# Reordering the first stage of a graph-attention kernel: rows on two queues, split products, Newton steps in a row, masks moved

## The chip, the cores and the metric

The kernel runs on one core of one Trainium2 chip. The metric is the device time of one execution in microseconds (us). Engine names: PE is the matrix engine (TensorE), PEld its weight loads, DVE the vector engine, ACT the scalar engine, POOL the GpSimd engine, SP the sync engine, which only issues DMAs here.

## What is computed

The reference, cut to what matters (8192 nodes, 256 features, softmax over the neighbours of each node):

```python
h = maximum(layernorm(x), 0.0)               # rows of x, eps 1e-5
H = h @ W_fc + b_fc
s_src = H @ w_att[:d]
s_dst = H @ w_att[d:]
scores = s_src[:, None] + s_dst[None, :] + b_att
scores = where(adj > 0, scores, -1e9)        # adj is int32, 8192 x 8192
alpha = softmax(scores, axis=1)
out = x + alpha @ H
```

In a softmax over a row the source term cancels, so the kernel needs only e = exp(s_dst - max), the 0/1 mask of the adjacency matrix, and one large product: mask @ (e * H), whose extra columns give the denominators.

## The kernel before, in words

**The H stage.** The 8192 rows of x lie in `g_ext`, 64 tiles of 128 rows, and are worked in 16 groups of 4 tiles (`NG`, `GT`). A group g passes through these steps, and each step is an engine's:

- DVE `group_statistics(g)` (L605): four BN_STATS (L580) and four aggregations (L583) give mean and variance. It waits for the group's DMA.
- ACT `deviation(g)` (L472): the square root of the variance, L474.
- DVE `newton_step(g, 0..4)` (L585): reciprocal L590, then four tiny steps (L593, L596, L599, L602) that refine 1/std and make `neg_mean`. With `newton_of=` each of the five is slipped between the statistics of a later group.
- `centre(g)`: tiles 0 and 1 on DVE (L628), tiles 2 and 3 on ACT (L479), into `y`, a buffer of two groups that the trace calls `late`.
- PE `turn(g)` (L347): eight transposes (L352) into `turn_acc`.
- ACT `turned_y(g)` (L482): two copies with the ReLU to `y_t` (L486), each followed by a read of its sum.
- PE `times_w(g)` (L355): for each of four tiles n two fp32 matmuls by `w_ext` (L360), each of which the trace records twice, so that a group has 16 records. `w_ext` is the weight matrix and two columns that DVE `weights()` (L631, four products at L636) fills.
- ACT `stored_g(g, m)` (L488): two tiles back to `g_ext` (L490).

PE takes them in the order turn(g+1), times_w(g). Two groups stand ahead of its loop; between them and the loop is a product for the norms (L373), which needs `squares()` of DVE. ACT has a loop `group(g)` (L507) with turned_y(g+1), deviation(g+3), centre(g+2) and stored_g(g) in turn. SP issues all loads of x, ACT the loads of the weights.

**Masks.** The adjacency is loaded by POOL in row tiles of 128 x 8192 as bf16 (`raw`, four slots), from the moment that the last group of x has landed. Per row tile DVE makes four masks (L683, `make_mask`) and four block transposes (L688, `transpose_mask`). `first_masks(j)` numbers these steps for the first three row tiles: j = 0 to 3 the masks of tile 0, 4 to 7 its transposes, 8 to 11 the masks of tile 1, and so on to 23. The tables `STATS_BEFORE` and `EARLY_STEPS` say which statistics and how many such steps DVE does in group g; in groups without statistics (9, 13, 14, 15) a mask step stands between each two Newton steps, ahead of the centring.

**The join and the main part.** When all of H is stored, DVE and PE find the maximum, ACT the exponentials, and each tile t of H is split in a high and a low fp16 part: `high_part` on ACT (L542), `low_part` on DVE (L760), which counts `lo_dve`. The main part is 64 row tiles x 64 tiles t x two products (L397 low, L400 high). The first three row tiles are worked side by side, piece by piece (`PIECES`), as the parts of H appear: PE waits for `lo_dve` of a piece's end, and does the piece for rows 0 and 1; from the piece that ends at `JOIN` on also for row 2, which then starts at t = 0. The engines' instruction streams are written out by hand, in the order in which each engine runs them.

Of the kernel before, what the change touches and what calls it, by code (L numbers as in the profile page):

```python
# [24 lines left out]
ACT = mybir.ActivationFunctionType  # L25
# [6 lines left out]
D = 256  # L32
NT = N // P
# [7 lines left out]
GT = 4  # L41
NG = NT // GT
DC = GT // 2
# [17 lines left out]
JOIN = 16  # L61


STATS_BEFORE = {1: (2,), 2: (3,), 3: (4,), 4: (5,), 5: (6, 7), 6: (8,), 7: (9, 10), 8: (11, 12), 10: (13,), 11: (14,), 12: (15,)}
EARLY_STEPS = [0] * 9 + [3, 2, 2, 2, 4, 4, 4]


LAST_PIECE = 12
PIECES = [(0, 2), (2, 4)] + [(t, t + 4) for t in range(4, NT - LAST_PIECE, 4)] + [(NT - LAST_PIECE, NT)]
# [3 lines left out]
RSTD_STEPS = 5  # L73
# [10 lines left out]
def build(nc, x, adj, w_fc, b_fc, w_att, b_att, scratch, out):  # L84
    with ExitStack() as ctx:
# [52 lines left out]
        g_ext = g_mem[:, SHIFT:]  # L138
# [121 lines left out]
        def _(sp):  # L260
            sp.dma_start(g_ext[:, 0:DC, 0:D], x_groups[0][:, 0:DC]).then_inc(x_first_in, 16)
            sp.dma_start(g_ext[:, DC:GT, 0:D], x_groups[0][:, DC:GT]).then_inc(x_in[0], 16)
# [79 lines left out]
        def _(pe):  # L342
# [12 lines left out]
            def times_w(g, k):  # L355
                pe.wait_ge(yt_ready, KH * (g + 1))
                for n in range(GT):
                    wait(pe, g_ready, GT * (g - 1) + n + 1 + (n + 1) % 2)
                    for h in range(KH):
                        mm = nc.tensor.matmul(g_acc[:, n, 0:NE], y_t[:, k, h, n * P:(n + 1) * P], w_ext[:, h],  # L360
                                              start=(h == 0), stop=(h == KH - 1))
                    mm.then_inc(g_psum, 1)

            turn(0, 0)
            pe.wait_ge(w_ready, 1)
            for g in range(2):
                turn(g + 1, (g + 1) % 2)
                times_w(g, g)
# [96 lines left out]
        def _(act):  # L465
            act.dma_start(w_ext[:, :, 0:D], w_fc.rearrange("(k p) d -> p k d", p=P)).then_inc(weights_in, 16)
            act.dma_start(wa_b[:], w_att.partition_broadcast(P)).then_inc(weights_in, 16)
            act.dma_start(b_all[:], b_fc.partition_broadcast(P)).then_inc(biases_in, 16)
            act.dma_start(shift_terms[:, 0:1], b_att.partition_broadcast(P)).then_inc(biases_in, 16)
            act.wait_ge(consts, 2)  # L470
# [22 lines left out]
            for n in range(DC, GT):  # L493
                centre(0, 0, n)
            deviation(1)
            turned_y(0, 0)
            for n in range(DC, GT):
                centre(1, 1, n)
            turned_y(1, 1)
            stored_g(0, 0)  # L500
# [74 lines left out]
        def _(dve):  # L575
# [120 lines left out]

            group_statistics(0)
            weights()
            for step in range(RSTD_STEPS):
                newton_step(0, step)  # L700
            centre(0)
            group_statistics(1)
            done = 0
            for g in range(1, NG):
                before = STATS_BEFORE.get(g, ())
                for k, later in enumerate(before):
                    group_statistics(later, newton_of=g if k == 0 else None)
                if not before:
                    for step in range(RSTD_STEPS):
                        newton_step(g, step)  # L710
                        if step < EARLY_STEPS[g]:
                            first_masks(done + step)
                centre(g)
                if g == 2:
                    squares()
                if g == 3:
                    shift()
                if g == 4:
                    largest_norm()
                if g == 8:  # L720
                    bound()
                if before:
                    for step in range(EARLY_STEPS[g]):
                        first_masks(done + step)
                done += EARLY_STEPS[g]
            mean_row()

# [152 lines left out]
```

## Time and profile before

| | us |
|---|---|
| Median of 3 runs | 1007.78 |
| Lowest and highest run | 1007.41, 1008.14 |
| The profiled execution | 1007.17 |
| Its span in the profile | 1005.4 |
| PE busy | 975.9 (97%) |
| DVE busy | 733.8 (73%) |
| ACT busy | 87.5 (9%) |
| Chain that ended last, on PE | 93% |
| of it L397 and L400 (main products) | 89% |

The profile is of one execution. Its span runs from the first to the last instruction. All starts below are us from the span's start. PE is nearly full over the whole span; the stretches in which it isn't lie in the first tenth. A granted clock of 1.00 is PE's full 2.4 GHz, 0.50 is 1.2 GHz.

### The profile page before, as it was taken

Reading aid. Unit: us, or ns where it says so; the run is one execution under the profiler, and the core shown is the slowest. Engines: PE = TensorE matmul, PEld = TensorE weight load, DVE = VectorE, ACT = ScalarE, POOL = GpSimd, SP = SyncE. Lnnn points to the kernel's source line nnn. Section 1 sums busy time; section 2 is a strip of 40 time slices with the busy share of each in tenths; the row PEclk is TensorE's granted clock in tenths of the full one; section 3 lists DMA queues with packets and bytes.
Section 4 is the critical chain, followed back from the end, with each engine's and each line's share of the span. In section 5 each row is a group of like instructions: output and inputs, shape, how many; then the busy total and the mean of one; then the engine's idle time right before and its main releaser. Section 6 shows DMA issues by size and latency. Waiting matters only on the chain.

```text
span 1005.4 us, 22164 instructions
## 1 busy us (share of the span) xinstructions
PE 975.9 (97%) x8587; PEld 868.2 (86%) x8587; DVE 733.8 (73%) x1367; ACT 87.5 (9%) x213; POOL 139.6 (14%) x262
## 2 busy tenths in 40 slices
PE   3998999999999999999999999999999999999997
PEld 2886888888888888888888888888888888888886
DVE  5995999987777876778777786767777777767611
ACT  3776800000000000000000000000000000000000
POOL 0310022121111111110111101111011111100000
PEclk9999999999999999999999999999999999999999
DMA  9997489999888898888888898888988889860000
GB/s 306 205 213 153 92 158 220 224 221 200 162 163 163 174 179 155 169 163 179 175 159 165 163 183 169 161 163 166 185 162 164 161 172 183 161 129 16 21 10 12
DMA packets 64486, 160.34 MB, mean 159 GB/s; under 512 B 6608, under 2 KB 31568, under 8 KB 64464
## 3 DMA queue, kind: packets, MB, share of 16 engines
q0 software_dynamic: 36864, 134.23, 69.8%
q1 hardware_dynamic: 26896, 25.18, 8.3%
q10 hardware_dynamic: 704, 0.66, 0.3%
q8 instruction: 11, 0.18, 0.1%
q14 instruction: 11, 0.09, 0.0%
HBM read 285.87 MB, written 8.39 MB: 293 GB/s over the span
## 4 chain that ended last, share of the span: by engine, by line
PE 93%; DVE 5%; issue 1%; ACT 1%; DMA 1%; ACTq 0%; SPq 0%; DVEq 0%
PE acc L400 45%; PE acc L397 44%; PE acc L360 3%; DVE stats L580 1%; PE turn_acc L352 1%; DVE turned L688 1%; DVE late L628 1%; DMA g_mem<-x 1%; DVE mask L683 0%; DVE g_mem L760 0%; DVE mean_var L583 0%; ACT late L479 0%; DVE rstd L590 0%; ACT L474 0%; ACT g_mem L490 0%
## 5 line engine op out<-in xcount | busy, mean ns | idle before, releaser
L400 PE MATMUL acc<-g_mem,turned 128*128 128x258 f16 x4096 | 895.6, 273 | 1.5 <-DVE g_mem L760 1.5
L397 PE MATMUL acc<-g_mem,turned 128*128 128x256 f16 x4096 | 895.5, 273 | 1.5 <-DVE g_mem L760 1.5
L400 PEld LDWEIGHTS acc<-g_mem,turned 128*128 128x128 fp8e4 x4096 | 401.4, 98 | 50.9 <-DVE g_mem L756 1.9
L397 PEld LDWEIGHTS acc<-g_mem,turned 128*128 128x128 fp8e4 x4096 | 401.6, 98 | 49.0 <-DVE g_mem L760 1.7
L683 DVE TENSOR_SCALAR mask<-raw 128x2048 fp8e4<-128x2048 bf16 x256 | 294.9, 1213 | 0.0
L688 DVE STREAM_TRANSPOSE turned<-mask 128x512 int32<-128x512 int32 x256 | 246.5, 1020 | 0.0
L246 POOL DMA_DIRECT2D raw<-adj x256 | 138.9, 544 | 745.9 <-DVE mask L683 671.6
L768 DVE COPY e_sums<-acc 128x2 f32<-128x2 f32 x64 | 10.1, 158 | 232.7 <-PE acc L400 232.7
L360 PE MATMUL acc<-w_ext,y_t 128*128 128x258 f32 x256 | 59.2, 385 | 0.0
L360 PEld LDWEIGHTS acc<-w_ext,y_t 128*128 128x128 f32 x256 | 48.2, 193 | 6.7
L352 PE MATMUL turn_acc<-ident,late 128*128 128x128 f32 x128 | 18.5, 293 | 18.6 <-ACT late L479 15.8
L352 PEld LDWEIGHTS turn_acc<-ident,late 128*128 128x128 f32 x128 | 15.8, 151 | 21.6 <-issue 18.0
L780 DVE SCALAR_TENSOR_TENSOR late<-acc,rden,late 128x256 f32<-128x256 f32 x64 | 31.0, 484 | 3.5
L777 DVE SCALAR_TENSOR_TENSOR late<-late,lonely 128x256 f32<-128x256 f32 x64 | 29.8, 466 | 0.0
L580 DVE BATCH_NORM_STATS2 stats<-g_mem 128x6 f32<-128x256 f32 x64 | 25.0, 398 | 4.9 <-DMA g_mem<-x 4.9
L766 DVE TENSOR_TENSOR late<-late,b_all 128x256 f32<-128x256 f32 x64 | 26.9, 420 | 0.0
L542 ACT ACTIVATE g_mem<-g_mem,es (+1 forms) x64 | 26.3, 495 | 3.9 <-DVE g_mem L760 3.5
L760 DVE SCALAR_TENSOR_TENSOR g_mem<-g_mem,es (+1 forms) x64 | 25.7, 475 | 0.0
L490 ACT ACTIVATE g_mem<-acc 128x516 f32 (+1 forms) x32 | 19.2, 599 | 15.3 <-PE acc L360 15.1
L479 ACT ACTIVATE late<-g_mem,neg_mean,rstd 128x256 f32 (+1 forms) x32 | 18.7, 594 | 6.1 <-DVE neg_mean L602 6.0
L486 ACT ACTIVATE y_t<-turn_acc 128x512 f32<-128x512 f32 x32 | 18.8, 594 | 3.7 <-PE turn_acc L352 3.7
L773 DVE TENSOR_SCALAR den<-den,inv_bound 128x1 f32<-128x1 f32 x64 | 13.7, 214 | 2.3
(61 smaller groups left out, 97.1 us busy)
## 6 DMA issues: line engine op xcount, KB each, us to landing
raw<-adj POOLq DMA_DIRECT2D x256, 512.0 KB, 9.2
late<-x SPq DMA_DIRECT2D x64, 128.0 KB, 7.6
out<-late SPq DMA_DIRECT2D x64, 128.0 KB, 6.9
g_mem<-x SPq DMA_DIRECT2D x15, 512.0 KB, 8.7
g_mem<-x SPq DMA_DIRECT2D x2, 256.0 KB, 4.7
w_ext<-L_gnn_W_fc ACTq DMA_DIRECT2D x1, 256.0 KB, 4.4
wa_b<-L_gnn_w_att ACTq DMA_DIRECT2D x1, 256.0 KB, 5.2
b_all<-L_gnn_b_fc ACTq DMA_DIRECT2D x1, 128.0 KB, 6.7
```

Of the source, the lines that this page charges most:

```text
L246: nc.gpsimd.dma_start(raw[q * QP:(q + 1) * QP, F * slot:F * (slot + 1)], adj_quarters[i, q]).then_inc(raw_in[slot], 16)
L352: mm = nc.tensor.transpose(turn_acc[:, h, n * P:(n + 1) * P], y[:, k, n, h * P:(h + 1) * P], ident[:])
L360: mm = nc.tensor.matmul(g_acc[:, n, 0:NE], y_t[:, k, h, n * P:(n + 1) * P], w_ext[:, h], start=(h == 0), stop=(h == KH - 1))
L397: return nc.tensor.matmul(acc[:, bank, 0:D], turned_t, low[:, t], start=False, stop=False)
L400: return nc.tensor.matmul(acc[:, bank, 0:D + 2], turned_t, high_e[:, t], start=(t == 0), stop=(t == NT - 1))
L542: nc.scalar.activation(high[:, t], g_ext[:, t, 0:D], ACT.Copy, scale=es[:, bass.ds(t, 1)]).then_inc(hi_ready, 1)
L580: nc.vector.bn_stats(stats[:, n], g_ext[:, GT * g + n, 0:D]).then_inc(stats_done, 1)
L683: nc.vector.tensor_scalar(mask[:, f], raw[:, F * slot + f], 0.0, None, ALU.is_gt, saturate=False).then_inc(masked, 1)
L688: nc.vector.transpose(turned[:, slot, :, f], words[:, f]).then_inc(transposed, 1)
L766: nc.vector.tensor_tensor(shifted, x_res[:, n], b_all[:], ALU.add).then_inc(epi_step, 1)
L777: nc.vector.scalar_tensor_tensor(base, g_mean, lonely[:, 0:1], shifted, ALU.mult, ALU.add).then_inc(epi_step, 1)
L780: nc.vector.scalar_tensor_tensor(y_out[:, n], acc[:, n, 0:D], rden[:, 0:1], base, ALU.mult, ALU.add).then_inc(out_ready, 1)
```

## The change

It touches the H stage and the first pieces of the main part. Nothing is added to what is computed. Line numbers after the change are 1 to 9 higher than before.

- **Loads:** the second half of group 0 (tiles 2 and 3) is issued as ACT's first DMA instead of SP's second. ACT's weight loads come one place later, SP's groups 1 to 15 one place earlier.
- **ACT's table** for the square root is loaded by hand right behind ACT's DMAs.
- **PE:** `times_w` of groups 0 and 1 is split in halves of two tiles: first half, the next group's turn, second half.
- **ACT:** turned_y(0) now stands ahead of deviation(1), and stored_g(0, 0) ahead of turned_y(1).
- **DVE's start:** Newton steps and centring of group 0 come ahead of `weights()`; group 1's Newton steps and centring come right behind its own statistics, and group 2's statistics behind those.
- **DVE's groups:** the statistics of group 13 move from group 10 to 9, of 14 from 11 to 10, of 15 from 12 to 11. Where a group has no statistics (12 to 15) the five Newton steps stand in a row, and all mask steps come behind the centring. The numbers of mask steps in groups 9 to 15 are 3, 1, 2, 3, 3, 3, 5 instead of 3, 2, 2, 2, 4, 4, 4, and three more stand behind `mean_row`, ahead of the wait for the last stored tile.
- **First pieces:** the piece (0, 2) is cut into (0, 1) and (1, 2), and `JOIN` is 8 instead of 16.

```diff
--- before.py
+++ after.py
@@ -58,15 +58,16 @@
 RING = 4
 UNROLL = 8
 FIRST_ROWS = 3
-JOIN = 16
-
-
-STATS_BEFORE = {1: (2,), 2: (3,), 3: (4,), 4: (5,), 5: (6, 7), 6: (8,), 7: (9, 10), 8: (11, 12), 10: (13,), 11: (14,), 12: (15,)}
-EARLY_STEPS = [0] * 9 + [3, 2, 2, 2, 4, 4, 4]
+JOIN = 8
+
+
+STATS_AHEAD = {2: (3,), 3: (4,), 4: (5,), 5: (6, 7), 6: (8,), 7: (9, 10), 8: (11, 12), 9: (13,), 10: (14,), 11: (15,)}
+EARLY_STEPS = {9: 3, 10: 1, 11: 2, 12: 3, 13: 3, 14: 3, 15: 5}
+LAST_STEPS = 3
 
 
 LAST_PIECE = 12
-PIECES = [(0, 2), (2, 4)] + [(t, t + 4) for t in range(4, NT - LAST_PIECE, 4)] + [(NT - LAST_PIECE, NT)]
+PIECES = [(0, 1), (1, 2), (2, 4)] + [(t, t + 4) for t in range(4, NT - LAST_PIECE, 4)] + [(NT - LAST_PIECE, NT)]
 SHIFT = 8
 TOP = 32768.0
 TINY = 1e-20
@@ -259,7 +260,6 @@
         @block.sync
         def _(sp):
             sp.dma_start(g_ext[:, 0:DC, 0:D], x_groups[0][:, 0:DC]).then_inc(x_first_in, 16)
-            sp.dma_start(g_ext[:, DC:GT, 0:D], x_groups[0][:, DC:GT]).then_inc(x_in[0], 16)
             for g in range(1, NG):
                 sp.dma_start(g_ext[:, GT * g:GT * (g + 1), 0:D], x_groups[g]).then_inc(x_in[g], 16)
 
@@ -352,9 +352,9 @@
                         mm = nc.tensor.transpose(turn_acc[:, h, n * P:(n + 1) * P], y[:, k, n, h * P:(h + 1) * P], ident[:])
                     mm.then_inc(yt_psum, 1)
 
-            def times_w(g, k):
+            def times_w(g, k, first=0, end=GT):
                 pe.wait_ge(yt_ready, KH * (g + 1))
-                for n in range(GT):
+                for n in range(first, end):
                     wait(pe, g_ready, GT * (g - 1) + n + 1 + (n + 1) % 2)
                     for h in range(KH):
                         mm = nc.tensor.matmul(g_acc[:, n, 0:NE], y_t[:, k, h, n * P:(n + 1) * P], w_ext[:, h],
@@ -363,9 +363,11 @@
 
             turn(0, 0)
             pe.wait_ge(w_ready, 1)
+
             for g in range(2):
-                turn(g + 1, (g + 1) % 2)
-                times_w(g, g)
+                times_w(g, g, end=GT // 2)
+                turn(g + 1, 1 - g)
+                times_w(g, g, first=GT // 2)
 
             pe.wait_ge(w_sq_ready, 1)
             pe.wait_ge(consts, 2)
@@ -463,10 +465,12 @@
 
         @block.scalar
         def _(act):
+            act.dma_start(g_ext[:, DC:GT, 0:D], x_groups[0][:, DC:GT]).then_inc(x_in[0], 16)
             act.dma_start(w_ext[:, :, 0:D], w_fc.rearrange("(k p) d -> p k d", p=P)).then_inc(weights_in, 16)
             act.dma_start(wa_b[:], w_att.partition_broadcast(P)).then_inc(weights_in, 16)
             act.dma_start(b_all[:], b_fc.partition_broadcast(P)).then_inc(biases_in, 16)
             act.dma_start(shift_terms[:, 0:1], b_att.partition_broadcast(P)).then_inc(biases_in, 16)
+            act.preload_act_table(ACT.Sqrt)
             act.wait_ge(consts, 2)
 
             def deviation(g):
@@ -492,12 +496,12 @@
             deviation(0)
             for n in range(DC, GT):
                 centre(0, 0, n)
+            turned_y(0, 0)
             deviation(1)
-            turned_y(0, 0)
             for n in range(DC, GT):
                 centre(1, 1, n)
+            stored_g(0, 0)
             turned_y(1, 1)
-            stored_g(0, 0)
             deviation(2)
             stored_g(0, 1)
             for n in range(DC, GT):
@@ -694,22 +698,25 @@
                 else:
                     transpose_mask(i, i, f)
 
+            def newton_all(g):
+                for step in range(RSTD_STEPS):
+                    newton_step(g, step)
+
             group_statistics(0)
+            newton_all(0)
+            centre(0)
             weights()
-            for step in range(RSTD_STEPS):
-                newton_step(0, step)
-            centre(0)
             group_statistics(1)
+            newton_all(1)
+            centre(1)
+            group_statistics(2)
             done = 0
-            for g in range(1, NG):
-                before = STATS_BEFORE.get(g, ())
-                for k, later in enumerate(before):
+            for g in range(2, NG):
+                ahead = STATS_AHEAD.get(g, ())
+                for k, later in enumerate(ahead):
                     group_statistics(later, newton_of=g if k == 0 else None)
-                if not before:
-                    for step in range(RSTD_STEPS):
-                        newton_step(g, step)
-                        if step < EARLY_STEPS[g]:
-                            first_masks(done + step)
+                if not ahead:
+                    newton_all(g)
                 centre(g)
                 if g == 2:
                     squares()
@@ -719,11 +726,13 @@
                     largest_norm()
                 if g == 8:
                     bound()
-                if before:
-                    for step in range(EARLY_STEPS[g]):
-                        first_masks(done + step)
-                done += EARLY_STEPS[g]
+                for j in range(done, done + EARLY_STEPS.get(g, 0)):
+                    first_masks(j)
+                done += EARLY_STEPS.get(g, 0)
             mean_row()
+            for j in range(done, done + LAST_STEPS):
+                first_masks(j)
+            done += LAST_STEPS
 
             dve.wait_ge(g_ready, NT)
             nc.vector.tensor_reduce(extremes[:, 0:1], g_ext[:, :, D], AX.X, ALU.max).then_inc(extremes_ready, 1)
```

**PE's start.** On PE, from its first instruction to its loop. `late` is the centred y, L352 a turn, L360 products by the weights, L373 (L375 after the change) the norms' product. Before:

```order
L341 UNCONDITIONAL_BRANCH
L352 MATMUL turn_acc<-ident,late 128x128 x16
L360 MATMUL acc<-w_ext,y_t 128x258 x8
L352 MATMUL turn_acc<-ident,late 128x128 x8
L360 MATMUL acc<-w_ext,y_t 128x258 x8
L373 MATMUL side_acc<-turned,ones_n 128x256 x2
```

and now:

```order
L352 MATMUL turn_acc<-ident,late 128x128 x8
L360 MATMUL acc<-w_ext,y_t 128x258 x4
L352 MATMUL turn_acc<-ident,late 128x128 x8
L360 MATMUL acc<-w_ext,y_t 128x258 x8
L352 MATMUL turn_acc<-ident,late 128x128 x8
L360 MATMUL acc<-w_ext,y_t 128x258 x4
L375 MATMUL side_acc<-turned,ones_n 128x256 x2
```

Four of group 0's products now stand between turn 0 and turn 1, and in front of turn 2 stand the rest of group 0 and half of group 1.

**DVE in group 15.** On DVE, from the centring of group 14 on. L590 (L594 after the change) is the first Newton step and needs ACT's deviation, L683 (L687) a mask, L688 (L692) a transpose, L628 (L632) the centring. Before:

```order
L628 TENSOR_SCALAR late<-g_mem,mean_var,rstd 128x256 x2
L590 RECIPROCAL rstd<-std 128x4
L683 TENSOR_SCALAR mask<-raw 128x2048
L593 SCALAR_TENSOR_TENSOR newton<-mean_var,rstd 128x4
L683 TENSOR_SCALAR mask<-raw 128x2048
L596 SCALAR_TENSOR_TENSOR newton<-newton,rstd 128x4
L683 TENSOR_SCALAR mask<-raw 128x2048
L599 SCALAR_TENSOR_TENSOR rstd<-newton,rstd 128x4
L688 STREAM_TRANSPOSE turned<-mask 128x16x32
L602 SCALAR_TENSOR_TENSOR neg_mean<-mean_var,rstd 128x2
L628 TENSOR_SCALAR late<-g_mem,mean_var,rstd 128x256 x2
L674 TENSOR_REDUCE y_sum<-y_sums 128x2
```

and now:

```order
L632 TENSOR_SCALAR late<-g_mem,mean_var,rstd 128x256 x2
L692 STREAM_TRANSPOSE turned<-mask 128x16x32 x3
L594 RECIPROCAL rstd<-std 128x4
L597 SCALAR_TENSOR_TENSOR newton<-mean_var,rstd 128x4
L600 SCALAR_TENSOR_TENSOR newton<-newton,rstd 128x4
L603 SCALAR_TENSOR_TENSOR rstd<-newton,rstd 128x4
L606 SCALAR_TENSOR_TENSOR neg_mean<-mean_var,rstd 128x2
L632 TENSOR_SCALAR late<-g_mem,mean_var,rstd 128x256 x2
L692 STREAM_TRANSPOSE turned<-mask 128x16x32
L687 TENSOR_SCALAR mask<-raw 128x2048 x4
L678 TENSOR_REDUCE y_sum<-y_sums 128x2
L681 TENSOR_SCALAR mean_rows<-ones_n,y_sum 128x128 x2
```

The mask steps of group 15 have left the Newton steps and stand behind the last centring.

**DVE behind the first low parts.** On DVE, from the exponentials' scaling on (L753 to L756, now L762 to L765). L760 (L769) is a low part. Before:

```order
L753 TENSOR_SCALAR es<-e,e_scale 128x64
L754 TENSOR_SCALAR g_mem<-e 128x64
L756 SCALAR_TENSOR_TENSOR g_mem<-e,g_mem 128x64
L760 SCALAR_TENSOR_TENSOR g_mem<-g_mem,es 128x256 x8
L688 STREAM_TRANSPOSE turned<-mask 128x16x32 x3
L255 TENSOR_LOAD direct
```

and now:

```order
L762 TENSOR_SCALAR es<-e,e_scale 128x64
L763 TENSOR_SCALAR g_mem<-e 128x64
L765 SCALAR_TENSOR_TENSOR g_mem<-e,g_mem 128x64
L769 SCALAR_TENSOR_TENSOR g_mem<-g_mem,es 128x256 x8
L692 STREAM_TRANSPOSE turned<-mask 128x16x32
L256 TENSOR_LOAD direct
```

One transpose instead of three stands between the eighth and the ninth low part.

## Rows read from the trace of the kernel before

**Rows 1.** The page's busy times, and PE's waits from 105 us to the end.

```profile
PE 975.9 (97%) x8587; PEld 868.2 (86%) x8587; DVE 733.8 (73%) x1367; ACT 87.5 (9%) x213; POOL 139.6 (14%) x262
...
PE acc L397 <- DVE g_mem L760: 1.5, 1, 1.5
```

**Rows 2.** Timeline 0 to 12 us: start, duration, engine, line, out<-in, [idle before <-releaser].

```profile
6.86 0.43 DVE L580 BATCH_NORM_STATS2 stats<-g_mem 128x6 f32<-128x256 f32 x1 [1.09 <-DMA g_mem<-x]
...
7.81 0.39 DVE L636 CUSTOM_DVE_ANT_0 turned<-w_ext,wa_b 128x256 f32<-128x256 f32 x1
7.98 1.28 ACT L474 ACT_TABLE_LOAD   x1 [7.98 <-DVE mean_var L583]
...
9.60 0.18 DVE L590 RECIPROCAL rstd<-std 128x4 f32<-128x4 f32 x1 [0.35 <-ACT std L474]
...
10.60 1.09 ACT L479 ACTIVATE late<-g_mem,neg_mean,rstd 128x256 f32<-128x256 f32 x2 [1.03 <-DVE neg_mean L602]
...
11.83 1.94 PE L352 MATMUL turn_acc<-ident,late 128*128 128x128 f32 x8 [11.83 <-ACT late L479]
```

**Rows 3.** The first loads: the half of group 0 issued at 1.41 us, and ACT's.

```profile
DMA to landing us min/median/max: 5.4/5.4/5.4
...
w_ext<-L_gnn_W_fc ACTq DMA_DIRECT2D x1, 256.0 KB, 4.4
...
b_all<-L_gnn_b_fc ACTq DMA_DIRECT2D x1, 128.0 KB, 6.7
```

**Rows 4.** Timeline 16 to 33 us.

```profile
16.29 1.94 PE L352 MATMUL turn_acc<-ident,late 128*128 128x128 f32 x8 [2.52 <-ACT late L479]
...
18.76 0.19 ACT L486 ACTIVATION_READ_ACCUMULATOR y_t<-turn_acc 128x1 f32 x1
...
21.79 0.18 DVE L590 RECIPROCAL rstd<-std 128x4 f32<-128x4 f32 x1 [5.83 <-ACT std L474]
...
24.69 1.07 PE L352 MATMUL turn_acc<-ident,late 128*128 128x128 f32 x8 [2.07 <-DVE late L628]
...
28.09 0.59 ACT L479 ACTIVATE late<-g_mem,neg_mean,rstd 128x256 f32<-128x256 f32 x1
...
29.94 1.04 PE L352 MATMUL turn_acc<-ident,late 128*128 128x128 f32 x8
```

**Rows 5.** Chain that ended last, 17 to 30 us: start, duration, piece.

```profile
18.23 2.65 PE acc L360 x8
```

**Rows 6.** Timeline of PE, 69 to 86 us.

```profile
69.21 1.03 PE L352 MATMUL turn_acc<-ident,late 128*128 128x128 f32 x8
...
75.15 1.09 PE L352 MATMUL turn_acc<-ident,late 128*128 128x128 f32 x8 [1.41 <-ACT late L479]
...
85.05 1.06 PE L352 MATMUL turn_acc<-ident,late 128*128 128x128 f32 x8 [0.78 <-issue]
```

**Rows 7.** Timeline of DVE, 49 to 94 us.

```profile
49.96 1.19 DVE L683 TENSOR_SCALAR mask<-raw 128x2048 fp8e4<-128x2048 bf16 x1
...
59.14 0.39 DVE L580 BATCH_NORM_STATS2 stats<-g_mem 128x6 f32<-128x256 f32 x1
...
61.73 1.98 DVE L688 STREAM_TRANSPOSE turned<-mask 128x512 int32<-128x512 int32 x2
...
93.82 0.27 DVE L729 TENSOR_REDUCE extremes<-g_mem 128x1 f32<-128x64 f32 x1 [6.11 <-ACT g_mem L490]
```

**Rows 8.** Timeline 97 to 106 us, DVE and PE.

```profile
97.50 3.28 DVE L760 SCALAR_TENSOR_TENSOR g_mem<-g_mem,es 128x256 f16<-128x256 f32 x8
...
98.48 0.37 PE L400 MATMUL acc<-g_mem,turned 128*128 128x258 f16 x1 [1.52 <-DVE g_mem L760]
...
100.69 2.93 DVE L688 STREAM_TRANSPOSE turned<-mask 128x512 int32<-128x512 int32 x3
...
105.23 0.28 PE L397 MATMUL acc<-g_mem,turned 128*128 128x256 f16 x1 [1.46 <-DVE g_mem L760]
```

**Rows 9.** Busy us of PE and PEld in a stretch, then the granted clock, DMA share, GB/s.

```profile
98.40:101.60 3.20, 3.12 (x15) 0.50 0.89 165
```

## The prediction, made before the change was timed

> **What bounds the kernel now.** I read the page first: PE is busy for 975.9 of 1005.4 us [rows 1]. From 105 us to the end PE waits for nobody; the only wait left is the one that ends at 105.23 [rows 1, 8]. So the main part is worth nothing to this change beyond its start. What can move is the time at which PE starts it, and that is set by the H stage. I call the start of turn g T(g). The timeline gives T(0) = 11.83, T(1) = 16.29, T(2) = 24.69, T(3) = 29.94 [rows 2, 4], T(12) = 69.21, T(13) = 75.15 and T(15) = 85.05 [rows 6]. The reader is to see two kinds of stretch in them. From T(3) to T(12) there are nine groups in 39.27 us, 4.36 us each, with no gap on PE: there PE is the bound. Before T(3) and behind T(12) it isn't: PE sits idle 11.83, 2.52 and 2.07 us before turns 0, 1 and 2, and 1.41 and 0.78 us before turns 13 and 15. Then comes the join, where PE has 1.46 us of idle time after 32 products [rows 8].
>
> **The start, T(0).** Path now: DVE is done with the first half of group 0 and sits idle 1.09 us until the second half lands at 6.86; 1.12 us later ACT has its variances, and loads its table for 1.28 us (7.98 to 9.26); 0.34 us later DVE starts the Newton steps at 9.60, and 2.23 us after that PE turns [rows 2].
> - The second half's place. It was issued second on SP at 1.41 and took 5.4 us; what stood first on ACT's queue, of the same 256 KB, was issued at 0.88 and took 4.4 us [rows 3], so landed at 5.28. The half takes that place, so I let it land by 5.77, when DVE is free. Bounds: as late as 6.86 (nothing gained) and no gain below 5.77.
> - The table load leaves the path: ACT's last DMA issue is over near 3.5 us (estimate: four issues were over at 2.9, and there is one more), and 1.28 us on top end before 5 us, while variances come at 6.89.
> - So Newton starts at 5.77 + 1.12 + 0.34 = 7.23, and T(0) = 7.23 + 2.23 = 9.46, 2.37 us sooner.
>
> The Trainium skill's page "DMA: Bandwidth & Descriptors" (section "Issuing engines are not separate DMA queues") speaks against the first item: DMAs of all issuers share the same 16 engines, and a second issuer saves only the issue time. Its result stands as the first rival below.
>
> **T(1).** Two paths meet. PE's: y_t(0) is complete 2.66 us after the turn's start (18.95 - 16.29) [rows 4], which gives 12.12, as deviation(1) no longer stands in front; 0.2 us of hand-over (estimate), then the first half of group 0's products, eight records that took 2.65 us at the slow pace of that stretch [rows 5]: 14.97. DVE's: centring ends at 7.23 + 1.0 + 0.65 = 8.9 (the wait of ACT for neg_mean shows the 1.0 [rows 2]); `weights()` needs wa_b, now third on ACT's queue, and what stood third landed at 1.94 + 6.7 = 8.64 [rows 3]; being twice as large it may come up to 1 us later (estimate). Four products of 0.39 us [rows 2] end at 10.5, group 1's statistics at 12.5 (2.59 us for a group with Newton and centring [rows 7], less 0.6), the Newton steps start at 12.8, and 2.23 us later PE can turn: 15.05. I take T(1) = 15.05, against 16.29. The Newton steps in a row save group 1 from the statistics that were interleaved.
>
> **T(2).** ACT used to reach deviation(2) only behind stored_g(0, 0), which waited for products that stood behind turn 1: DVE idled 5.83 us for it [rows 4]. Now y_t(1) is complete at 15.05 + 2.66 = 17.71, deviation takes 0.33 (as 9.26 to 9.60), and 2.90 us after the Newton start PE turned (21.79 to 24.69) [rows 4]. T(2) = 20.94. PE's own work gets there earlier or just later: 15.05 + 1.94 + 2.65 + 1.7 = 21.3 if only the second half of group 0 runs at the slow pace, 20.4 if neither does. This is the term that the pace decides; its bounds are 0.5 us less and 1.3 us more (all slow: 22.3).
>
> **T(3).** Behind turn 2 the order of ACT and DVE is the old one: ACT's last centring of group 3 ended 28.68 - 24.69 = 3.99 us after T(2) [rows 4], and 0.14 us go to the hand-over [rows 2]. PE's work up to T(3) took 5.25 us and is now half a group (about 1.7 us) shorter, 3.6 us, so it hides. T(3) = 20.94 + 4.13 = 25.07, **4.87 us sooner**. The later loads don't hold this up: SP's groups move one place forward, and DVE never waited for them from group 1 on (the row at 6.86 is the last such wait I find).
>
> **The late groups.** At 4.36 us per group from T(3), T(15) would be 29.94 + 52.36 = 82.30, and was 85.05: **2.75 us** lost to masks between Newton steps, which leave. Is DVE then fast enough? In the old kernel's time, DVE starts group 9 at 49.9. Up to the centring of group 15 it now has three groups with statistics (2.59 each [rows 7]), four without (1.0 + 0.65 each), 8 masks of at most 1.19 and 7 transposes of at most 0.98 [rows 7]: 49.9 + 7.8 + 6.6 + 9.5 + 6.9 = 80.7, against T(15) = 82.3. ACT wants neg_mean sooner: its second centring started 3.40 us after the turn before [rows 4], the first about 1.07 before that, so at T(14) + 2.33 = 80.27; DVE gives it at 80.0. The same sum for group 10 gives 58.0 against 58.5. Slack of 0.3 to 0.5 us, then, and it hides. The rest of the masks (9 steps of the first 24, of which 8 now stand ahead of the wait for the last store) fits: from T(15) to the end of that wait are 8.8 us (93.82 - 85.05) [rows 6, 7], and mean_row with 4 masks and 4 transposes is about 9.3 us from 80.7, over at 90 against 91. POOL's loads of row tiles 4 and 5 wait for masks 3 and 11, which come no later. The first mask comes at about 47.6; at 49.96 it found its tile landed without a wait [rows 7], so it may wait between nothing and 2.4 us. I take nothing; the rest counts to the second rival.
>
> **The join.** PE's first product now waits for one low part, not two: 3.28/8 = **0.41 us sooner** [rows 8]. Behind eight low parts stands one transpose instead of three (2.93 us [rows 8]), and row 2 joins as soon as it is done. PE then has 32 products of rows 0 and 1 until 103.8 and 16 of row 2 at about 0.11 us, until 105.5 in the old time and 105.1 with the 0.41; low part 12 is there at 101.8 + 1.64 = 103.4. So the idle **1.46 us** [rows 8] goes. If DVE's branch (L255) takes up to 1 us unhidden, it is still in time.
>
> **Sum.** 4.87 + 2.75 + 0.41 + 1.46 = 9.49. The profiled execution took 1007.17; less 9.49 is 997.7. The median of the runs stands 0.6 above it, so I predict **998.3 us**.
>
> **Rivals.**
> - *The second queue gives only issue time.* Then the half lands at 6.86 - 0.52 = 6.34, 0.57 us later than I took, and the path carries this through: **998.9**. For it: the DMA engines were moving over 300 GB/s then. Against: first places landed after 4.4 us, the second after 5.4 [rows 3]. Chance 0.17. This is what the Trainium skill's rule makes of it.
> - *DVE comes late in groups 10 to 15.* The slack is small, and if a mask costs 0.1 us more the loss of 2.75 us is back, in part or in whole: up to **1001.0**. Chance 0.14.
> - *The idle time at the join stays*, as DVE's branch or ACT's high parts hold the ninth low part: **999.8**. Chance 0.07.
> - *Slower: PE stays at half clock.* Its first groups run in shorter bursts, with three gaps ahead of T(3). At the slow pace a group takes 1.94 + 2 x 2.65 = 7.24 us instead of 4.36 [rows 4, 5], 2.88 more; in the products' start the granted clock was 0.50, 1.2 GHz, after an almost idle stretch [rows 9]. Four slow groups take all of the gain and 2 us more; six give 998.3 + 17.3 = **1015.6**. Against it: the gaps shrink from 2.52 and 2.07 us to under 1 us, and the old ones didn't bring the slow pace back. Chance 0.05.
> - *Given back:* the main part is not the bound of PE alone, and PE waits in it for masks: **1007.8**. DVE is the engine to fear, but it also does two transposes fewer there. Chance 0.03.
>
> **How the numbers follow.** My forecast has 0.54. A difference under 0.2% (2 us) can't be told from no change. Only the last two cases are not faster by more: faster 0.92, same 0.03, slower 0.05. For the range I take the pace's bounds at T(2) (0.5 less, 1.3 more), the landing's 1.1 more, the slack at the late groups up to 2.75 more, and about 1.5 less for hand-overs that I took too long: 996.3 to 1001.5.
>
> **What would show it.** In the changed profile: the table load before 5 us; PE's first turn near 9.5; DVE's wait for ACT's deviation(2) nearly gone, T(2) near 20.9 and T(3) near 25.1; twelve groups of 4.36 us without a gap, T(15) near 77.4; the first fp16 product near 90.4 and none of PE's 1.46 us idle after it. I am wrong if T(3) is later than 27, if PE idles before turns 10 to 15, or if a wait of PE appears behind the join.

## The result, and the profile after

The changed kernel took 998.19 us (median of 4 runs, 997.70 to 999.39) against 1007.88 us before, measured beside it; the ratio is 0.9909 [0.9897, 0.9921]. Forecast were 998.3 us. The profiled execution took 998.11 us with a span of 996.4, 9.0 less than before's 1005.4.

Timeline of the changed kernel's first 25 us (start, duration, engine, line, out<-in, idle before and its releaser), to be held against [rows 2] and [rows 4]:

```profile
3.77 1.28 ACT L473 ACT_TABLE_LOAD   x1 [3.77 <-issue]
4.54 0.75 DVE L584 BATCH_NORM_STATS2 stats<-g_mem 128x6 f32<-128x256 f32 x2 [3.38 <-DMA g_mem<-x]
...
6.72 0.18 DVE L594 RECIPROCAL rstd<-std 128x4 f32<-128x4 f32 x1 [0.43 <-ACT std L478]
...
8.96 1.94 PE L352 MATMUL turn_acc<-ident,late 128*128 128x128 f32 x8 [8.96 <-ACT late L483]
9.05 0.43 DVE L640 CUSTOM_DVE_ANT_0 turned<-w_ext,wa_b 128x256 f32<-128x256 f32 x1 [0.71 <-DMA wa_b<-L_gnn_w_att]
...
11.77 3.78 PE L360 MATMUL acc<-w_ext,y_t 128*128 128x258 f32 x8 [0.87 <-ACT y_t L490]
...
15.34 1.46 PE L352 MATMUL turn_acc<-ident,late 128*128 128x128 f32 x8
...
17.55 0.29 ACT L478 ACTIVATE std<-mean_var,eps 128x4 f32<-128x4 f32 x1
17.88 0.18 DVE L594 RECIPROCAL rstd<-std 128x4 f32<-128x4 f32 x1 [1.76 <-ACT std L478]
...
20.79 1.07 PE L352 MATMUL turn_acc<-ident,late 128*128 128x128 f32 x8 [0.50 <-DVE late L632]
...
24.92 1.09 PE L352 MATMUL turn_acc<-ident,late 128*128 128x128 f32 x8 [0.46 <-ACT late L483]
```

The table load lies ahead of the first statistics. The second half of group 0 has no wait of its own any more. T(0) is 8.96 instead of 11.83, T(1) 15.34 instead of 16.29, T(2) 20.79 instead of 24.69 and T(3) 24.92 instead of 29.94. DVE waits 1.76 us for the deviation of group 2 instead of 5.83.

The late turns of the same kernel (timeline of PE, against [rows 6]), and then its join (timeline of DVE and PE, against [rows 8]):

```profile
64.24 1.03 PE L352 MATMUL turn_acc<-ident,late 128*128 128x128 f32 x8
...
68.60 1.03 PE L352 MATMUL turn_acc<-ident,late 128*128 128x128 f32 x8
...
77.33 1.06 PE L352 MATMUL turn_acc<-ident,late 128*128 128x128 f32 x8
```

```profile
89.96 3.28 DVE L769 SCALAR_TENSOR_TENSOR g_mem<-g_mem,es 128x256 f16<-128x256 f32 x8
93.16 1.04 DVE L692 STREAM_TRANSPOSE turned<-mask 128x512 int32<-128x512 int32 x1
94.12 3.22 DVE L769 SCALAR_TENSOR_TENSOR g_mem<-g_mem,es 128x256 f16<-128x256 f32 x8
...
90.55 0.37 PE L402 MATMUL acc<-g_mem,turned 128*128 128x258 f16 x1 [0.17 <-DVE g_mem L769]
...
94.75 0.27 PE L399 MATMUL acc<-g_mem,turned 128*128 128x256 f16 x1
```

From T(3) to T(15) there are 52.41 us, 12 groups of 4.37, with no idle time in front of a turn. PE has no gap behind its first fp16 product. But its products stay at the slow pace, 0.21 us apart, until 94.75: 4.2 us, where before they did so for 3.4 (98.48 to 101.86). This time, from the first fp16 product to the first at the quick pace, is called the slow stretch below. The windows of the changed kernel, PE alone (stretch, its length, PE's busy time and matmuls, then granted clock, DMA share and GB/s):

```profile
88.00:90.50 2.50, 2.37 (x6) 0.50 1.05 210
90.50:94.60 4.10, 4.05 (x20) 0.50 1.07 237
94.80:96.80 2.00, 2.00 (x20) 1.00 1.07 227
```

The clock had already fallen to 0.50, 1.2 GHz, at 87.9 us, during the small matmuls of the maximum, after PE had been nearly idle from 85.4. In the kernel before it fell only with the first product, at 98.4. Why it fell earlier in the changed kernel no run shows.

The two spans balance: 7.72 us of gain at T(15); 0.18 lost again up to the first low part (T(15) to it: 12.45 before, 12.63 now); 1.64 us gained from there to the last product (901.83 and 900.19 us), and 0.18 lost in the tail. Together 9.00.

### The profile page after: what moved, and what is told of

Read it like the earlier page. It is cut to its first block, busy times and chain, and to the rows that moved or that the text cites. A ratio compares the mean times of both kernels' runs of the same rounds, so it can differ in the third digit from the quotient of the medians.

```text
span 996.4 us, 22165 instructions
## 1 busy us (share of the span) xinstructions
PE 977.3 (98%) x8587; PEld 868.7 (87%) x8587; DVE 734.8 (74%) x1367; ACT 87.0 (9%) x213; POOL 139.5 (14%) x262
## 4 chain that ended last, share of the span: by engine, by line
PE 97%; DVE 1%; ACT 1%; DMA 0%; issue 0%; ACTq 0%
PE acc L402 45%; PE acc L399 45%; PE acc L360 5%; PE turn_acc L352 1%; DMA g_mem<-x 0%; DVE stats L584 0%; ACT late L483 0%; ACT y_t L490 0%; DVE mean_var L587 0%; DVE late L632 0%; ACT g_mem L494 0%; DVE turned L647 0%; PE side_acc L388 0%; ACT std L478 0%; DVE late L789 0%
## 5 line engine op out<-in xcount | busy, mean ns | idle before, releaser
L687 DVE TENSOR_SCALAR mask<-raw 128x2048 fp8e4<-128x2048 bf16 x256 | 294.3, 1212 | 0.0
L692 DVE STREAM_TRANSPOSE turned<-mask 128x512 int32<-128x512 int32 x256 | 245.5, 1015 | 0.0
L360 PE MATMUL acc<-w_ext,y_t 128*128 128x258 f32 x256 | 60.3, 389 | 0.9 <-ACT y_t L490 0.9
L360 PEld LDWEIGHTS acc<-w_ext,y_t 128*128 128x128 f32 x256 | 48.4, 194 | 8.0 <-issue 1.2
L352 PE MATMUL turn_acc<-ident,late 128*128 128x128 f32 x128 | 18.0, 287 | 9.9 <-ACT late L483 9.4
L352 PEld LDWEIGHTS turn_acc<-ident,late 128*128 128x128 f32 x128 | 15.8, 149 | 12.4 <-issue 10.2
L769 DVE SCALAR_TENSOR_TENSOR g_mem<-g_mem,es (+1 forms) x64 | 25.8, 483 | 0.0
```

Of the source, the lines that this page charges most:

```text
L352: mm = nc.tensor.transpose(turn_acc[:, h, n * P:(n + 1) * P], y[:, k, n, h * P:(h + 1) * P], ident[:])
L687: nc.vector.tensor_scalar(mask[:, f], raw[:, F * slot + f], 0.0, None, ALU.is_gt, saturate=False).then_inc(masked, 1)
L692: nc.vector.transpose(turned[:, slot, :, f], words[:, f]).then_inc(transposed, 1)
L769: nc.vector.scalar_tensor_tensor(low[:, t], g_ext[:, t, 0:D], es[:, bass.ds(t, 1)], high[:, t], ALU.mult, ALU.subtract).then_inc(lo_dve, 1)
```

## The experiments

All ran beside the kernel before. The medians of the three groups of runs for it were 1007.31, 1007.38 and 1007.57 us. The first four take the change apart.

**E1, the front alone.** To the kernel before:

```diff
-            sp.dma_start(g_ext[:, DC:GT, 0:D], x_groups[0][:, DC:GT]).then_inc(x_in[0], 16)
+            act.dma_start(g_ext[:, DC:GT, 0:D], x_groups[0][:, DC:GT]).then_inc(x_in[0], 16)
...
+            act.preload_act_table(ACT.Sqrt)
...
-                turn(g + 1, (g + 1) % 2)
-                times_w(g, g)
+                times_w(g, g, end=GT // 2)
+                turn(g + 1, 1 - g)
+                times_w(g, g, first=GT // 2)
```

with ACT's and DVE's starts as in the change.

> The kernel before with the front part of the change alone (loads on two queues, table loaded early, products of groups 0 and 1 split, ACT's and DVE's new start); masks, Newton steps in late groups, pieces and JOIN as before. Theory (the parts add up): T(3) near 24.9 as in the changed kernel, late idle times of 1.4 and 0.8 us and the 1.46 us at the join all still there: about 5.0 us under the kernel before. Rival (masks wait for their tile when they come earlier, so the late groups give part of it back): 3 to 4 us under it, with a DVE wait on raw near 47 us.

Measured: 1002.16 us, 5.15 under the kernel before, ratio 0.9951 [0.9937, 0.9965]. T(3) is 25.06. The late idle times and that of the join are there as before (timeline of PE, E1):

```profile
70.32 1.09 PE L351 MATMUL turn_acc<-ident,late 128*128 128x128 f32 x8 [1.41 <-ACT late L482]
...
80.21 1.06 PE L351 MATMUL turn_acc<-ident,late 128*128 128x128 f32 x8 [0.77 <-issue]
...
100.38 0.28 PE L398 MATMUL acc<-g_mem,turned 128*128 128x256 f16 x1 [0.83 <-DVE g_mem L769]
```

The idle time at the join is 0.83 us instead of 1.46, as the slow stretch in front of it was 4.6 us instead of 3.4, and PE was done with its 32 products 0.6 us later. The masks, 5 us sooner (the first at 45.14), still found their tile landed. The first theory holds.

**E2, the late groups alone.** To the kernel before: the two tables, the Newton steps in a row, the mask steps behind the centring, and

```diff
+            for j in range(done, done + LAST_STEPS):
+                first_masks(j)
+            done += LAST_STEPS
```

> The kernel before with the late groups of the change alone (statistics one group earlier, Newton steps in a row, masks behind the centring, three mask steps ahead of the last wait); JOIN stays 16 and the first piece (0, 2). Theory 1 (the idle time at the join came from the three transposes behind the eighth low part): 2.75 + 1.46 = 4.2 us under the kernel before, no idle time after the first products; if the longer stretch at 0.50 granted clock comes along as in the changed kernel, 3.7. Theory 2 (it is JOIN = 8 that removed it): 2.75 us, the idle time still there.

Measured: 1003.52 us, 3.79 under, ratio 0.9960 [0.9947, 0.9974]. From T(3) = 31.05 to T(15) = 83.41 are 52.36 us with no gap, and PE has none behind its first fp16 product at JOIN = 16. So the late idle time and the one at the join are both DVE's mask work in the wrong place. In this profile T(3) came 1.1 us late: the first loads landed 0.3 us later than in the kernel before, and the products of group 0 ran slow for longer (the 16 records took 5.54 us instead of 4.59). The span gained 3.5 us with this delay in it, so the size can't tell 3.7 from 4.2 us; the missing gap speaks for theory 1.

**E3, the join alone.** To the kernel before:

```diff
-JOIN = 16
+JOIN = 8
-PIECES = [(0, 2), (2, 4)] + ...
+PIECES = [(0, 1), (1, 2), (2, 4)] + ...
```

> The kernel before with JOIN = 8 and the piece (0, 2) cut in two, nothing else. By my sum the row 2 work of 16 products covers the three transposes too (low part 12 at 105.3, PE busy until 105.5): theory 1 for this part: 1.46 + 0.41 = 1.9 us under the kernel before. Theory 2 (first piece worth only 0.2, and PE stays longer at granted clock 0.50 when it starts sooner): 1.0 to 1.4 us. Theory 3 (JOIN alone does nothing as long as the transposes are there): 0.2 to 0.4 us.

Measured: 1005.79 us, 1.52 under, ratio 0.9985 [0.9976, 0.9994]; no gap on PE behind the first fp16 product. Theory 1 holds in its mechanism (row 2's 16 products cover all three transposes, with a slow stretch of 3.8 us); the size lies between those of the first two theories, and the third fell.

**E4, the change with JOIN = 16.**

```diff
-JOIN = 8
+JOIN = 16
```

> The changed kernel with JOIN set back to 16. Theory 1 (one transpose instead of three is enough to keep PE fed; JOIN and the moved transposes are two cures of one wait): same as the changed kernel within 0.2 us. Theory 2 (JOIN = 8 is what removed the idle time): 1.0 to 1.5 us slower than the changed kernel.

Measured: 997.79 us (996.88 to 998.41), ratio 0.9904 [0.9888, 0.9919], beside 0.9909 of the change; no gap on PE. JOIN = 8 and the moved transposes are two cures of one wait of 1.46 us: E3 has only the first, E2 and E4 only the second, and none of them has the gap. But their slow stretches were 3.8, 3.6 and 5.7 us, and a slow PE reaches the end of its 32 products later. A quick PE would begin the last 16 of them with the eighth low part, at 93.5 us in E4, and be done 16 x 0.11 = 1.8 us later, at 95.2 or 95.3; low part 12 is there at about 96.0. By this estimate JOIN = 16 would leave a gap of about 0.7 us again where PE is quick; no run shows it. The sum of the medians doesn't settle how often the wait is counted: E1, E2 and E3 together gain 10.5 us, the change gained 9.7 the first time and 10.9 in E9.

**E5, the second half back on SP.**

```diff
+            sp.dma_start(g_ext[:, DC:GT, 0:D], x_groups[0][:, DC:GT]).then_inc(x_in[0], 16)
-            act.dma_start(g_ext[:, DC:GT, 0:D], x_groups[0][:, DC:GT]).then_inc(x_in[0], 16)
```

> The changed kernel with the second half of group 0 back on SP as its second DMA. Theory 1 (the first place on a queue lets it land with the first half): the half lands at 6.5 to 6.9 instead of by 5.3, T(0) is 1.2 to 1.6 us later (10.2 to 10.5 instead of 8.96), and the path carries it to the end: 1.1 to 1.5 us slower than the changed kernel. Theory 2 (a second issuing queue saves only the issue time, 0.5 us): T(0) 0.5 us later, 0.5 us slower.

Measured: 998.37 us (998.02 to 1000.44), ratio 0.9916 [0.9903, 0.9930]. The timeline of E5:

```profile
4.95 0.75 DVE L584 BATCH_NORM_STATS2 stats<-g_mem 128x6 f32<-128x256 f32 x2 [3.79 <-DMA g_mem<-x]
...
6.80 0.43 DVE L584 BATCH_NORM_STATS2 stats<-g_mem 128x6 f32<-128x256 f32 x1 [1.02 <-DMA g_mem<-x]
...
10.50 1.94 PE L353 MATMUL turn_acc<-ident,late 128*128 128x128 f32 x8 [10.50 <-ACT late L483]
```

T(0) is 10.50, 1.54 later than in the change, T(3) 26.49, 1.57 later: the trace speaks for theory 1. The total of this profile is no later than the change's (both spans 996.4): its slow stretch was 1.0 us instead of 4.2, which is worth 1.0 us from the first low part to the last product (899.19 instead of 900.19), and its tail was 0.4 us shorter. The repeated change of E9, with a slow stretch of 1.2 us, is the fairer yardstick: against it T(0) and T(3) of E5 are both 1.22 us later, and its span is 1.4 us longer (996.4 and 995.0).

**E6, no table load by hand.** The line `act.preload_act_table(ACT.Sqrt)` is left out.

> The changed kernel without the table load by hand, so that ACT loads the table when the first square root comes up. Theory 1: the load of 1.28 us stands behind the variances again, T(0) 1.3 us later (10.25), 1.3 us slower. Theory 2 (DVE's wait for wa_b at 9.05 and PE's other path absorb it): T(1) moves by under 0.7 us, under 0.7 us slower.

Measured: 998.39 us (997.26 to 999.61), ratio 0.9908 [0.9892, 0.9923]. T(0) is 10.62, T(1) 17.01, T(3) 26.45: the whole table load is on the path again (timeline of E6), and theory 2's absorption by the wait for wa_b doesn't happen at T(3). The first half of group 0 also landed 0.4 us later here, so about 1.1 of the 1.53 us at T(3) are the load's. The median doesn't resolve it; the spans, with slow stretches of 4.0 and 4.2 us, differ by 1.1 us (997.5 and 996.4).

```profile
6.77 1.28 ACT L477 ACT_TABLE_LOAD   x1 [6.77 <-DVE mean_var L586]
8.06 0.30 ACT L477 ACTIVATE std<-mean_var,eps 128x4 f32<-128x4 f32 x1
8.39 0.18 DVE L593 RECIPROCAL rstd<-std 128x4 f32<-128x4 f32 x1 [1.71 <-ACT std L477]
```

**E7, products not split.**

```diff
-                times_w(g, g, end=GT // 2)
-                turn(g + 1, 1 - g)
-                times_w(g, g, first=GT // 2)
+                turn(g + 1, (g + 1) % 2)
+                times_w(g, g)
```

> The changed kernel with PE's old order turn(g+1), times_w(g) for groups 0 and 1; ACT and DVE keep the new one. Theory 1 (the split is what lets ACT reach deviation(2) early): ACT's stored_g(0, 0) waits for products behind turn 1, deviation(2) comes at 21.5 to 22.5 instead of 17.55, T(2) near 25, T(3) near 30: 4.5 to 5.5 us slower than the changed kernel, so that nearly all of the front's gain is gone. Theory 2 (the sooner loads and Newton steps carry the gain): T(3) stays under 27.5 and it is at most 2.5 us slower.

Measured: 1003.46 us, ratio 0.9963 [0.9949, 0.9977], 5.3 us slower than the change. Timeline of E7:

```profile
15.31 1.94 PE L352 MATMUL turn_acc<-ident,late 128*128 128x128 f32 x8 [4.12 <-ACT late L481]
...
20.79 0.60 ACT L492 ACTIVATE g_mem<-acc 128x516 f32<-128x516 f32 x1 [5.73 <-PE acc L360]
...
22.76 0.18 DVE L592 RECIPROCAL rstd<-std 128x4 f32<-128x4 f32 x1 [6.21 <-ACT std L476]
...
25.66 1.07 PE L352 MATMUL turn_acc<-ident,late 128*128 128x128 f32 x8 [3.15 <-ACT late L481]
```

T(0) is as early as in the change (9.25), and T(2) is 1.0 us later than in the kernel before. ACT's stored_g(0, 0), which now stands ahead of turned_y(1), waits 5.73 us for products behind turn 1, and deviation(2) behind it. Under this order of ACT the split carries all of the front's gain (T(3) is 30.92). What the new orders of ACT and DVE are worth without the split, or the split with ACT's old order, no run shows.

**E8, the old numbers of mask steps.**

```diff
-EARLY_STEPS = {9: 3, 10: 1, 11: 2, 12: 3, 13: 3, 14: 3, 15: 5}
-LAST_STEPS = 3
+EARLY_STEPS = {9: 3, 10: 2, 11: 2, 12: 2, 13: 4, 14: 4, 15: 4}
+LAST_STEPS = 2
```

> The changed kernel with the old numbers of mask steps in groups 9 to 15 (3, 2, 2, 2, 4, 4, 4) and two steps behind mean_row, the steps still behind the centring: 17 instead of 15 steps stand ahead of the centring of group 15. Theory 1 (DVE has about 1.3 us of slack at neg_mean of group 15, two steps take 2.1 us): PE idles 0.4 to 0.9 us before turn 15, nothing before the others, 0.4 to 0.9 us slower than the changed kernel. Theory 2 (the place behind the centring is all that counts): no idle time, same.

Measured: 997.70 us (997.07 to 998.01), ratio 0.9901 [0.9886, 0.9917]. The median is 0.5 us under the change's and not 0.4 to 0.9 over it. The timeline has idle time of 0.37 us, just under the forecast range, and none before the other late turns; T(14) to T(15) took 4.89 us instead of 4.36:

```profile
76.68 0.60 ACT L483 ACTIVATE late<-g_mem,neg_mean,rstd 128x256 f32<-128x256 f32 x1 [1.21 <-DVE neg_mean L606]
...
78.35 0.84 PE L352 MATMUL turn_acc<-ident,late 128*128 128x128 f32 x6 [0.37 <-issue]
```

So two mask steps more use up the slack of group 15; the place behind the centring is worth most, the numbers little.

**E9 to E12, the slow stretch.** The stretch at the slow pace behind the first fp16 product was 1.0 to 5.7 us in the profiles so far. Four kernels ran side by side: the change again, and two sets of fillers on PE, transposes of the identity into a PSUM bank that nobody reads then.

```diff
+            fill(10)
             pe.wait_ge(extremes_ready, 3)
...
+            fill(4)
             pe.wait_ge(max_step, 2)
...
             mm.then_inc(g_mean_psum, 1)
+            fill(12)
```

is the set at the join; the set at the start is

```diff
+            fill(10)
+            pe.wait_ge(x_first_in, 16)
+            fill(8)
+            pe.wait_ge(std_ready, 1)
+            fill(8)
             turn(0, 0)
```

> The changed kernel itself, beside the three that follow, as their yardstick. All theories: T(0) near 9.0, T(3) near 25, first fp16 product near 90.6, 998.2 us. What they differ in is the stretch at the slow pace after the first fp16 product: it was 3.4 us in the kernel before, 4.2 in the changed one, and 1.0 to 5.7 in the experiments. Theory 1 (it is chance in each execution): it comes out different here. Theory 2 (it is fixed by the program): 4.2 us again.

> The changed kernel with 26 more transposes of the identity on PE between the last product of the H stage and the first fp16 product (10, 4 and 12, each behind the work that stands there), into a PSUM bank that nobody reads then; they compute nothing that is used. Theory 1 (PE's clock falls because PE is idle there, and the slow products cost half of their stretch): granted clock 1.00 throughout, slow stretch gone, 1.5 to 2.3 us faster than the changed kernel. Theory 2 (the clock falls for another reason): stretch as before, no change. Slower if the fillers hold up the two matmuls of the maximum: each 0.11 us late.

> The changed kernel with 26 transposes of the identity on PE ahead of turn 0 (10 at once, 8 once the first half of group 0 has landed, 8 once the deviation of group 0 is there). Theory 1 (the slow pace of turn 0, the first products and turn 1 comes from a PE that had been idle): turn 0 in 1.07 us instead of 1.94, the first eight records of products in 1.9 instead of 3.8, T(1) near 14.8 as y of group 1 then bounds it, T(3) 1.0 to 1.3 us sooner, 1.0 us faster. Theory 2 (T(2) hangs on ACT and DVE alone): T(3) moves by under 0.4 us.

> Both sets of fillers. Theory 1: the gains add up, 2.5 to 3.3 us faster than the changed kernel, about 995.3 us. Theory 2 (only one of the two is real): no more than the better of them.

| | median us (ratio) | T(3) | first low part | slow stretch | low part to last product |
|---|---|---|---|---|---|
| E9 the change again | 996.64 (0.9891) | 25.27 | 90.13 | 1.2 | 899.20 |
| E10 fillers at the join | 996.77 (0.9890) | 25.30 | 90.16 | 0 | 899.20 |
| E11 fillers at the start | 996.43 (0.9886) | 23.86 | 88.72 | 5.7 | 900.89 |
| E12 both | 995.82 (0.9883) | 24.47 | 89.33 | 0 | 899.18 |
| the change, first time | 998.19 (0.9909) | 24.92 | 89.96 | 4.2 | 900.19 |

The slow stretch is from the first fp16 product to the first at the quick pace; the last column is from the start of the first low part to the start of the last product. The slow stretch isn't fixed by the program: the same kernel had 4.2 and 1.2 us in two profiles, and medians of 998.19 and 996.64 go with them. Fillers at the join keep the granted clock at 1.00 from 85 us on and end the slow stretch in both kernels that have them; that PE's idling lets it fall is shown. What decides whether the slow stretch is 1 or 6 us in kernels whose PE did the same work stays open. And the fillers gain nothing over 1.2 us of it. The reason stands in the timeline of E10:

```profile
90.16 3.28 DVE L777 SCALAR_TENSOR_TENSOR g_mem<-g_mem,es 128x256 f16<-128x256 f32 x8
...
90.78 0.27 PE L410 MATMUL acc<-g_mem,turned 128*128 128x258 f16 x1
...
93.50 0.28 PE L407 MATMUL acc<-g_mem,turned 128*128 128x256 f16 x1 [0.55 <-DVE g_mem L777]
```

At the quick pace PE is done with the first 16 products before the eighth low part is there, and waits for it. The column says the same: 899.2 us is a floor (E5 and E8 have 899.19 too, with 1.0 us). A slow stretch up to about 2.2 us hides behind DVE's low parts, and each microsecond beyond costs about half of one: 2.9 us give 899.59 (E7), 4.2 give 900.19, 5.7 give 900.89 and 900.95 (E11, E4). Theory 1's 1.5 to 2.3 us for E10 fell.

At the start the fillers do what theory 1 says: turn 0 in 1.06 us, eight records in 1.98 instead of 3.78, T(3) at 23.86, 1.4 us sooner than in E9. The median of E11 gained only 0.2 us of the 1.0 forecast; its slow stretch of 5.7 us took 1.7 back. In E12 T(3) is 0.8 us sooner. The quick pace came in the middle of turn 0 there, but that isn't what held it up: with quick records turn 1 waits for DVE's centring (T(1) is 14.67 in E11 and 15.28 in E12), and DVE's `weights()` got wa_b 0.6 us later. Timelines of E11 and, below it, of E12:

```profile
8.98 0.43 DVE L650 CUSTOM_DVE_ANT_0 turned<-w_ext,wa_b 128x256 f32<-128x256 f32 x1 [0.61 <-DMA wa_b<-L_gnn_w_att]
```

```profile
9.58 0.43 DVE L653 CUSTOM_DVE_ANT_0 turned<-w_ext,wa_b 128x256 f32<-128x256 f32 x1 [1.11 <-DMA wa_b<-L_gnn_w_att]
```

E12 has the lowest median, but its interval [0.9866, 0.9899] overlaps the change's [0.9875, 0.9908]; that it is better isn't shown. Its forecast of 2.5 to 3.3 us missed: it is 0.8 us under E9.

## Why the prediction was right, and where it missed

**The total.** It came out within 0.1 us by two misses that cancel, and this is luck. The steps were forecast at 4.87, 2.75, 0.41 and 1.46 us, 9.49 in all. The spans show 5.02, 2.70, 0.2 and 1.1, 9.0 in all, so the profiled execution took 998.11 us and not 997.7. And the median stood 0.1 us above the profiled execution, not the 0.6 that I added.

**T(0).** Forecast 9.46, measured 8.96. The table load left the path, though it began at 3.77 and ended at 5.05, somewhat later than told (E6: without it T(0) is 1.66 us later, 1.28 of them the load and the rest variances that came later). The second half landed 4.0 us after its issue, at 4.9. The first half came sooner too, at 4.54 instead of 4.93, which I had not forecast and which is in part chance: in the other kernels with this start DVE began at 4.57 to 4.93, and the repeated change had T(0) = 9.28. E5 puts 1.54 us on the place in the queue, or 1.22 against the repeated change. The Trainium skill's page "DMA: Bandwidth & Descriptors" (section "Issuing engines are not separate DMA queues") has it that a second issuer saves only its issue time. For this one transfer the runs show 1.2 to 1.5 us against 0.5 us of issue, and the rival built on the rule fell. For the transfers together the trace agrees with the page's account of shared engines. The loads from memory in the changed kernel's list of DMA issues (KB each, us to landing):

```profile
g_mem<-x ACTq DMA_DIRECT2D x1, 256.0 KB, 4.0
...
w_ext<-L_gnn_W_fc ACTq DMA_DIRECT2D x1, 256.0 KB, 6.0
wa_b<-L_gnn_w_att ACTq DMA_DIRECT2D x1, 256.0 KB, 7.1
```

What the half gained, the weights lost: 4.4 us for w_ext became 6.0, and 5.2 for wa_b became 7.1, for which DVE waited 0.71 us. That cost nothing here, as PE's path bound T(1); in E11 and E12 it did.

**T(1).** Forecast 15.05 on DVE's path, measured 15.34 on PE's. The term for the eight records was mis-sized: I took 2.65 us [rows 5], which held both paces; all slow they took 3.57 (11.77 to 15.34), 0.45 each. With T(0) 0.5 us sooner the errors nearly cancelled. The same mistake made the price of a slow group in the fourth rival too low (7.2 us; eight records at 3.57 make it 9.1).

**T(2) and T(3).** Forecast 20.94 and 25.07, measured 20.79 and 24.92, by the steps named: early deviation(2), then the old order. E7 shows that the split is the step that carries them.

**The late groups.** Forecast 2.75 us, measured 2.70 (5.02 gained at T(3), 7.72 at T(15)), and 2.75 in E2 (55.11 from T(3) to T(15) became 52.36). DVE's slack was larger than the 0.3 us that I gave: neg_mean of group 15 was there at 74.0, not 75.1, as the 15 mask steps took 0.7 us less than their single durations (15.7 instead of 16.4), and the four groups without statistics 0.6 us less than my 1.65 each (6.0 instead of 6.6). E8 puts the slack under two steps.

**The join.** Here two terms were mis-sized. The 0.41 us for the first low part became 0.2 (first product 4.45 us after the first reduction on DVE, instead of 4.66), because the clock was already at 0.50 when the matmuls of the maximum ran: the first low part came 3.86 us after that reduction instead of 3.68. The 1.46 us of idle time did go, but only 1.1 us came of it from the first product on (906.92 and 905.85 us to the end of the span). The step that failed is the silent one that the slow stretch stays 3.4 us: it was 4.2. In the repeated run it was 1.2 us, and the kernel gained 10.9 us, 1.4 more than forecast. That the first set of runs came out at 998.2 owes something to this chance. And the first piece isn't worth 0.41 us when PE is quick, as then the eighth low part decides.

**The other rivals.** PE left the slow pace before T(2), as before; the main part waits nowhere, and PE is at granted clock 1.00 in it.

## What to carry to other kernels

Where an in-order engine waits for a product, look at what stands ahead of that product on the other engine: half a group moved in front of a turn was worth 5 us here, together with an order of ACT made for it (E7), a load's place in a queue 1.2 to 1.6 us at T(3) (E5), a table load 1.1 to 1.3 (E6). Put long filler work behind the last short step that someone waits for, not between the short steps. When two edits each remove the same wait, count it once. For terms under 2 us read the times of the trace rather than medians, as the slow stretch moved the median of one kernel by 1.5 us; and know their own scatter, 0.3 us at T(0) here.

## What the runs showed of the hardware

- PE's pace behind an idle stretch: fp16 products 0.21 us apart at granted clock 0.50 and 0.11 at 1.00. The slow stretch lasted 1.0 to 5.7 us in kernels whose PE did the same work there, 4.2 and 1.2 us in one and the same; with fillers, none.
- At the program's start the fp32 records were 0.45 us apart (11.77 to 15.34) and later 0.22, with a granted clock of 1.00 in the profile's windows for both. But the trace has no clock record ahead of 16.2 us; its first, of 1.00, begins there, inside turn 1, whose eight records took 1.46 us instead of 1.94. In the kernel before the first begins at 19.9 us, in E2 at 22.1, in E11 at 6.2, each time where the records become quick. So the 1.00 ahead of the first record is no reading, and the spacing tells the pace there. With fillers ahead, the eight records took 1.98 us instead of 3.78.
- Two loads of 256 KB, each first on its queue, landed at 4.5 and 4.9 us (the first at up to 4.9 in other profiles); both on one queue, at 4.95 and 6.8 (E5).
